# Order of the columns of a normalised activation: written batch-major, read with a stride by the products

**Profiler page.** The page is one execution under the profiler, slowest core; times in us unless marked ns, Lnnn a source line. Parts: engine busy times, 40 slices in busy tenths (PEclk is TensorE's granted clock), DMA queues, the critical chain, the costliest instruction groups (busy, mean ns, idle before and its releaser), DMA issues.

```text
span 1491.6 us, 27057 instructions
## 1 busy us (share of the span) xinstructions
PE 1312.0 (88%) x11442; PEld 615.8 (41%) x11442; DVE 1000.6 (67%) x1654; ACT 609.7 (41%) x1076; POOL 225.2 (15%) x170
## 2 busy tenths in 40 slices
PE   4799999999999999935859999997989999998788
PEld 3343434434344443322324554454434455454343
DVE  7766677676767777467866688877545777546642
ACT  5255555555556564445413333332234232332220
POOL 5576445454400000000000000000000000000000
PEclk9699999999999999967878999998999999998889
DMA  7868655565522200000213433333123343332101
GB/s 261 319 244 316 249 203 202 202 220 200 199 104 89 118 2 1 2 28 29 70 44 110 111 121 93 108 113 112 63 81 121 100 121 117 97 124 90 60 15 43
DMA packets 52632, 182.62 MB, mean 122 GB/s; under 512 B 6496, under 2 KB 6880, under 8 KB 50464
## 3 DMA queue, kind: packets, MB, share of 16 engines
q1 hardware_dynamic: 50928, 178.58, 34.7%
q0 software_dynamic: 576, 2.10, 0.4%
q10 hardware_dynamic: 1008, 0.23, 0.1%
HBM read 148.37 MB, written 32.51 MB: 121 GB/s over the span
## 4 chain that ended last, share of the span: by engine, by line
PE 66%; DVE 23%; ACT 4%; DMA 3%; issue 3%; SPq 1%; DVEq 0%; ACTq 0%
PE ps L752 14%; PE ps L593 13%; PE ps L533 6%; PE ps L580 6%; PE ps L564 6%; PE ps L676 4%; PE ps L791 3%; PE ps L882 3%; DVE arena L1505 3%; DVE arena L1502 3%; DMA arena<-norm_rows 2%; DVE arena L1310 2%; PE ps L946 1%; DVE arena L1340 1%; PE ps L659 1%
## 5 line engine op out<-in xcount | busy, mean ns | idle before, releaser
L1340 DVE TENSOR_REDUCE arena<-ps 128x1 f32<-128x802 f32 x256 | 248.4, 989 | 146.0 <-PE ps L564 144.5
L1051 ACT ACTIVATE arena<-ps 128x512 f32<-128x512 f32 (+1 forms) x416 | 228.7, 596 | 162.3 <-PE ps L580 160.2
L752 PE MATMUL ps<-arena,wh 128*128 128x512 f16 x1024 | 255.1, 406 | 10.5 <-ACT arena L1137 10.5
L752 PEld LDWEIGHTS ps<-arena,wh 128*128 128x128 f16 x1024 | 104.0, 104 | 144.8 <-issue 31.8
L580 PE MATMUL ps<-arena 104*128 104x512 f16 (+1 forms) x416 | 156.7, 388 | 0.3 <-ACT arena L1051 0.3
L593 PE MATMUL ps<-arena 128*32 128x256 f32 (+1 forms) x1664 | 134.2, 394 | 3.9 <-DVE arena L1359 3.9
L564 PE MATMUL ps<-arena 96*128 96x401 f16 x512 | 133.6, 345 | 4.6 <-issue 2.9
L593 PE MATMUL ps<-arena,ones 128*32 128x256 f32 (+1 forms) x1664 | 129.3, 383 | 0.0
L752 PE MATMUL ps<-arena,wl 128*128 128x512 f16 x512 | 121.0, 379 | 0.0
L465 POOL TENSOR_TENSOR wl<-wst,wh 128x1024 f16<-128x1024 f32 x50 | 107.4, 2148 | 4.2
L533 PE MATMUL ps<-arena 128*64 128x400 f32 (+1 forms) x512 | 103.5, 551 | 1.9 <-DVE arena L1322 1.6
(11 more groups left out here) (233 smaller groups left out, 1665.7 us busy)
## 6 DMA issues: line engine op xcount, KB each, us to landing
arena<-in_ctx SPq DMA_DIRECT2D x16, 3202.0 KB, 11.8
wst<-in_w SPq DMA_DIRECT2D x52, 512.0 KB, 7.4
wh<-w SPq DMA_DIRECT2D x46, 512.0 KB, 3.6
wl<-w SPq DMA_DIRECT2D x46, 512.0 KB, 4.5
arena<-norm_rows SPq DMA_DIRECT2D x64, 256.0 KB, 4.9
w<-wh SPq DMA_DIRECT2D x48, 256.0 KB, 4.2
w<-wl SPq DMA_DIRECT2D x48, 256.0 KB, 5.2
norm_rows<-arena SPq DMA_DIRECT2D x16, 256.0 KB, 2.0
```

Of the source, the lines that this page charges most:

```text
L752: last = mm(bank(j), a[:, c, j % 2, :], b[:, c, :], start=(k == 0), stop=(k == 3 * VC - 1))
L1051: f(pr[k % 2][0:nk, 512 * q:512 * q + 512], ps[0:nk, n % 2, :], ACT.Exp, scale=SC).then_inc(s_exp, 1)
L1340: V.tensor_reduce(mxp[:, n // 2, n % 2:n % 2 + 1], ps[:, o:o + 2, 0:KB], AX.XY, ALU.max).then_inc(s_itemfree, 1)
```

**Timings so far.**

| | before |
|---|---|
| median of 3 runs | 1498.29 us (1494.27 to 1500.08) |
| the profiled execution | 1493.38 us, its span 1491.6 us |
| mean granted TensorE clock | 0.917 |
| TensorE busy | 1312.0 us, 88% |
| VectorE busy | 1000.6 us, 67% |
| ScalarE busy | 609.7 us, 41% |
| chain that ended last | PE 66%, DVE 23%, ACT 4%, DMA 3%, issue 3% |
| value and gate products on that chain (PE ps L676) | 4% |

**Computes.**

```python
x = x + xattn(layernorm(x), ctx, ...)
x = x + attn(layernorm(x), W_in, dw_weight, dw_bias, W_bc, W_out, skip, A_log, dt_bias)
x = x + ffn(layernorm(x), ...)

# attn, B=16, T=64, DI=1024, H=32
proj = einsum('btd,od->bto', x, W_in)
gate, value_raw, params = proj[..., :DI], proj[..., DI:2*DI], proj[..., 2*DI:]
conv = dw_bias + sum(xp[:, k:k+T, :] * dw_weight[:, k] for k in range(4))   # over time
value = silu(conv)
dt, kd = f(params)              # feeds a recurrence over time
...                             # recurrence, then
y = (y + skip * value) * silu(gate)
out = einsum('bti,oi->bto', y, W_out)
```

**Patch.** The two parts of layer norms 2 and 3 are written in the order in which the transposes leave them (batch, then time). The matmuls of values, gates and parameters take their moving operand through a view that goes over time, then batch: neighbouring columns are 64 elements apart. Their results have the same order in PSUM as before. VectorE's low part is one instruction for a tile, where it was two.

```diff
-        def by_batch(a):
-
-            return a.rearrange("p c (t b) -> p c b t", b=HB)
+        def by_time_order(a):
+
+            return a.rearrange("p (b t) -> p t b", b=HB)
...
# wide (values, gates), TensorE
-                        last = mm(dst, a[:, c, cols], b[:, c, :], start=(k == 0), stop=(k == 3 * DC - 1))
+                        last = mm(dst.rearrange("p (t b) -> p t b", b=HB), a[:, c, cols], by_time_order(b[:, c, :]), start=(k == 0), stop=(k == 3 * DC - 1))
...
# params, TensorE
-                        last = mm(ps[64 * hf:64 * hf + 64, 4, :], a[:, c, :], b[:, c, :], start=(k == 0), stop=(k == 3 * DC - 1))
+                        last = mm(ps[64 * hf:64 * hf + 64, 4, :].rearrange("p (t b) -> p t b", b=HB), a[:, c, :], by_time_order(b[:, c, :]), start=(k == 0), stop=(k == 3 * DC - 1))
...
# layer_norm, ScalarE
-                        f(by_batch(hi_t)[:, :, 2 * i:2 * i + 2, :], src.rearrange("p c (b t) -> p c b t", b=2), ACT.Copy,
+                        f(hi_t[:, :, i * P:(i + 1) * P], src, ACT.Copy,
                           scale=XS).then_inc(hi, 1)
...
# normalise, VectorE
-                        for e in range(2):
-                            ins = V.scalar_tensor_tensor(by_batch(lo_t)[:, :, 2 * i + e, :], src[:, :, T * e:T * e + T], XS,
-                                                         by_batch(hi_t)[:, :, 2 * i + e, :], ALU.mult, ALU.subtract)
-                        ins.then_inc(lo, 1)
+                        cols = slice(i * P, (i + 1) * P)
+                        V.scalar_tensor_tensor(lo_t[:, :, cols], src, XS, hi_t[:, :, cols], ALU.mult,
+                                               ALU.subtract).then_inc(lo, 1)
```

**Forecast.** It took the chain through the normalised halves' split, then TensorE's value and gate products, as the bound. Strided reads lose 83 us, the split saves 13: +70 us, predicted 1565 us, range 1482 to 1605.

**After the run.**

| | before | after |
|---|---|---|
| median | 1497.44 us (1494.27 to 1500.08, 4 runs) | 1722.24 us (1719.03 to 1724.45, 4 runs) |
| span of the profiled execution | 1491.6 us | 1717.3 us |
| mean granted TensorE clock | 0.917 | 0.835 |
| TensorE busy | 1312.0 us | 1562.8 us |
| VectorE busy | 1000.6 us | 986.3 us |

What follows compares the result with a forecast made beforehand.

Steps and rivals of the forecast that it cites:

- Its own sum, +70 us: Whole kernel: 83 us lost to strided reads minus 13 us saved by the faster split.
- a doubling, some 220 ns a matmul: Values, gates and parameters: strided f16 reads cost that much extra; gates lose 41 us, values 37, parameters 5, together 83.
- f32 weight loads of 64 columns: TensorE's only comparable reads, it said: 149 ns contiguous, 211 ns 32 bytes apart, so strided moving reads probably cost time.
- The gain from the faster split: Normalised halves: contiguous writes cut 14.0 to 6.5 us and 9.0 to 4.5; with 1.2 us of wait, about 13 saved.
- all of this gain lies on the critical path: Split between attention and first value products: the about 13 us saved is all on the path.
- some 4 us of the values' loss: Value products: 0.14 us of slack a product behind VectorE, so values lose about 37 us where gates lose 41.
- The strongest way to the other side: TensorE streams strided f16 columns at full rate; only 13 us saved remain, about 1485 us; faster by over 0.5%: 0.27.
- a third more per matmul: Strided value, gate and parameter matmuls: an extra of a third each would give about 1513 us; no separate chance given.

Runs made afterwards that it cites:

- run 128: Not a kernel's label: groups of four adjacent f16 columns, 128 bytes apart, in the changed kernel with eight column orders and contiguous parameter reads; 1560.62 us.

**Why the prediction was wrong.**

- The direction was right (slower); the size was not. The prediction said 1565 us (1482 to 1605) and the kernel takes 1722.24 us. Its own sum, +70 us on 1498.29 us, gives 1568 us; these 3 us explain nothing. The main cause of the outcome is the strided moving read of 384 value and gate matmuls and 24 of the parameters: each takes 0.861 us instead of about 0.22, because each of its 512 f16 columns comes from another 16 bytes of SBUF. With the strided reads alone the kernel took 1735.48 us, 238 us above the kernel before; with the contiguous split alone it took 1482.37 us.
- The step that failed is the size of the read's price, the term "a doubling, some 220 ns a matmul"; that there is a price was right. The extra is 0.645 us (0.861 against 0.216), three times that. In the sum it stood for 83 us; the four stretches of products lost 229 us by the two traces and the parameters 9.5 us.
- Why the term was mis-sized: it leaned on f32 weight loads of 64 columns, 149 ns contiguous and 211 ns at 32 bytes, and took from them a factor, rounded up, and not a price for each column. The difference of 62 ns over 64 columns is about 1 ns a column; put on 512 columns it would have given some 0.5 us more a matmul, nearer to the truth than the doubling that was picked. The prediction called these loads the only comparable reads. They were not: the kernel before also streams moving columns with a stride, 64 f32 columns 32 bytes apart in the small products of the kernels stage (L791), next to 64 contiguous ones in the outputs stage (L812), here with min, median and max ns of one matmul:

```profile
L791 PE MATMUL ps<-arena x2048: 293/302/379, 806.9 to 1366.1; 32*64 32x64 f32 x187
...
L812 PE MATMUL ps<-arena x1024: 212/216/311, 819.6 to 1375.4; 64*32 64x64 f32 x171
```

- That pair differs by 86 ns over 64 columns, 1.3 ns a column, and an estimate from it for 512 columns is 0.69 us more a matmul, close to the 0.645 us measured. It is no clean pair, since the weights' tiles differ and the strided one's weights are strided too, so part of that closeness is luck. ScalarE's and VectorE's f16 writes 16 bytes apart, at 2.44 and 2.43 us against 0.63 and 0.68 contiguous, also stood at a factor of about four. The prediction used these rows for the gain only.
- The gain from the faster split was right: 13 us forecast, 15 us measured with the contiguous split alone, and 13.2 us between the kernel with both parts and the one with the strided reads alone.
- That all of this gain lies on the critical path held: with both parts the last transposes before the products end 12.9 us earlier.
- The prediction let some 4 us of the values' loss vanish in waits for VectorE. That was right in kind and small beside the rest: the values of the first half lost 52.9 us and not the 8 x 7.7 = 62 us of eight products, as part of the longer products covers waits, and matmuls at a clock of 0.50, that were there before. In the gates and the second half's values little was hidden (58 to 60 us lost each).
- The strongest way to the other side, strided columns at full rate and a kernel of about 1485 us, did not happen; nor did the milder price, a third more per matmul and about 1513 us. There was no case for four times as long, and so the range ended 117 us too low.
- TensorE's granted clock was not in the prediction. It falls to 0.50 in the strided stretches, but strided matmuls at 1.00 and 0.50 keep the same pace, 0.859 and 0.861 us, so it explains none of their time.

**What to carry to other kernels.**

A layout that is written once and read by many matmuls should be paid for on the writing side: here the strided writes cost 15 us in all and the strided reads 238 us. Each element of a half is written once; the 17 products of the half stream a low part 17 times and a high part, which stands in two of a product's three terms, 34 times. Before a moving operand is given a stride, count how many of its columns come from each 16 bytes: in these 512-column f16 matmuls at a granted clock of 1.00 four columns keep the pace (0.221 and 0.226 us against 0.216), two double the time (0.435 and 0.449 us), one makes it four times as long (0.861 and 0.900 us). A reordering in the matmul's output is no way around it either: with contiguous reads and f32 results written 32 bytes apart a matmul took 0.429 us, and the kernel 1554.46 us.

**What the runs showed of the hardware that I had not expected.**

- What counts is how many columns share 16 bytes, and not how far the next ones lie: runs of four f16 columns, each run 128 bytes from the last, stream at 0.221 us a matmul, single columns only 16 bytes apart at 0.900 us. Single columns 128 bytes apart were even a little faster, 0.861 us; why is open, and was not tried.
- The pace of such a read does not follow the granted clock: 0.859 us at 1.00 and 0.861 us at 0.50. The pace of a contiguous read does, 0.216 us and 0.426 us, and so does that of a strided output, 0.429 us and 0.853 us.
- The granted clock falls to 0.50 in stretches where TensorE shows as busy all the time: 10.00 of 10 us in each window from 720 to 770 us of the changed kernel, among its values. The busy share does not tell when it falls, though: with the strided output instead, the whole engine was busy 29.82 of 30 us among the gates of the first half, and the clock stayed at 1.00. The window of the whole engine there (length, then busy us of PE, PEld, DVE, ACT and POOL with counts, granted clock, DMA share, GB/s):

```profile
1020.00:1050.00 30.00, 29.82 (x193) 11.26 (x192) 16.71 (x26) 5.03 (x8) 0.00 (x0) 1.00 0.21 57
```

- The fall costs the neighbours: 64 short matmuls of the outputs stage (64x64 f32) took 2.24 us between two strided products, at 0.50, and 1.38 us in the kernel before, at 1.00.
